# Sums of the expert output moved behind the list work of VectorE

**Profiler page.** One profiled execution on the slowest core, in us unless ns is written; L12 is line 12 of the kernel. 1 busy time (PEld: TensorE's weight loads), 2 busy tenths in 40 slices (PEclk: granted clock), 3 DMA queues, 4 the chain that ended last, 5 costly groups with the idle time before them and its releaser, 6 DMA issues.

```text
span 1054.8 us, 18513 instructions
## 1 busy us (share of the span) xinstructions
PE 1022.3 (97%) x6782; PEld 904.4 (86%) x6782; DVE 744.7 (71%) x1640; ACT 792.1 (75%) x1238; POOL 475.0 (45%) x422
## 2 busy tenths in 40 slices
PE   7899999999998999999999999999999999999998
PEld 6778888888877888899889998889989888998897
DVE  5688999898877888985456656466465655557656
ACT  4668888888577887777778777788786787877773
POOL 2124423323344444445554455554445555444574
PEclk9999999999999999999999999999999999999999
DMA  8066867433238554445645636846557566377863
GB/s 264 7 135 186 218 176 163 126 76 81 67 109 129 124 152 136 121 121 144 153 97 131 162 81 147 210 112 171 126 121 204 100 155 145 82 228 221 273 180 123
DMA packets 149947, 151.82 MB, mean 144 GB/s; under 512 B 62048, under 2 KB 137440, under 8 KB 146912
## 3 DMA queue, kind: packets, MB, share of 16 engines
q1 hardware_dynamic: 116016, 105.09, 32.9%
q0 software_dynamic: 33024, 44.75, 23.7%
q10 hardware_dynamic: 816, 0.79, 0.2%
HBM read 89.45 MB, written 52.76 MB: 135 GB/s over the span
## 4 chain that ended last, share of the span: by engine, by line
PE 75%; DVE 10%; ACT 8%; issue 5%; DMA 2%; POOL 1%; DVEq 0%; ACTq 0%; POOLq 0%
PE psum L2020 32%; PE psum L1990 24%; PE psum L1808 8%; PE psum L1916 4%; PE psum L1827 2%; PE psum L1938 1%; DVE place L422 1%; DVE st L1285 1%; PE psum L440 1%; ACT xf L1144 1%; DVE hs L1349 1%; ACT w L1189 1%; DMA w_raw<-ffn_rows 1%; DVE w_raw L1541 1%; DVE hit L220 1%
## 5 line engine op out<-in xcount | busy, mean ns | idle before, releaser
L2020 PE MATMUL psum<-xT,w 128*128 128x512 f32 x1536 | 366.4, 396 | 1.6 <-DVE xT L1578 1.3
L1990 PE MATMUL psum<-w,hidT 128*128 128x256 f32 x3072 | 358.2, 277 | 1.2 <-DVE hidT L1598 1.1
L1990 PEld LDWEIGHTS psum<-w,hidT 128*128 128x128 f32 x3072 | 355.0, 188 | 3.6 <-DVE hidT L1598 1.6
L1001 POOL DMA_INDIRECT ffn_rows<-rows_y,idx_cur x120 | 229.5, 1912 | 284.0 <-issue 234.9
L2020 PEld LDWEIGHTS psum<-xT,w 128*128 128x128 f32 x1536 | 285.5, 189 | 62.7 <-DVE xT L1578 1.7
L1598 DVE TENSOR_TENSOR hidT<-hf,hidT 128x512 fp32r<-128x512 f32 x256 | 175.6, 689 | 163.5 <-ACT hidT L1262 163.2
L1258 ACT ACTIVATE hf<-psum 128x512 f32<-128x512 f32 x256 | 152.9, 597 | 64.8 <-PE psum L2020 44.5
L462 POOL DMA_INDIRECT rows_in<-x_rows,idx_cur x128 | 132.0, 1032 | 82.8 <-DVE idx_cur L433 47.1
L1262 ACT ACTIVATE hidT<-hf 128x512 fp32r<-128x512 f32 x256 | 161.8, 632 | 8.1
L1160 ACT ACTIVATE rows_y<-psum,g_cur 128x256 f32<-128x256 f32 x124 | 51.6, 467 | 83.6 <-PE psum L1990 83.6
L422 DVE TENSOR_TENSOR place<-row_id,slot_u 128x1024 bf16<-128x1024 bf16 x64 | 76.3, 1222 | 1.1
(11 more groups left out here) (210 smaller groups left out, 1210.5 us busy)
## 6 DMA issues: line engine op xcount, KB each, us to landing
w_raw<-in_L_ffn_w SPq DMA_DIRECT2D x30, 1024.0 KB, 7.0
normalised_rows<-rows_in SPq DMA_DIRECT2D x20, 512.0 KB, 3.0
rows_q<-normalised_rows SPq DMA_DIRECT2D x80, 128.0 KB, 3.9
x_rows<-x SPq DMA_DIRECT2D x16, 516.0 KB, 3.8
x_buf<-in_L_attn_x SPq DMA_DIRECT2D x16, 512.0 KB, 5.8
ffn_rows<-scratch SPq DMA_DIRECT2D x8, 1024.0 KB, 8.0
x_buf<-bias_bc POOLq DMA_DIRECT2D x16, 512.0 KB, 7.1
scratch<-x_rows SPq DMA_DIRECT2D x13, 512.0 KB, 8.3
```

The costliest lines, as they stand in the source:

```text
L1001: pool.indirect_dma_start(acc_dram[b], bass.IndirectOffsetOnAxis(ap=idx_cur[u % 4][:, t:t + 1], axis=0), rows_y[u % 2][:, t, :], None, com ...
L1990: ins = pe.matmul(y_tile(u, t), hidT[qs][:, k, t * P:(t + 1) * P], w2_s[n % 2][qm][:, k, :], start=(x_ == 0), stop=(x_ == len(terms) - 1))
L2020: ins = pe.matmul(h_bank(u, m), w1_s[n % 2][qs][:, k, m * P:(m + 1) * P], xT[qm][:, k, :], start=(x_ == 0), stop=(x_ == len(terms) - 1))
```

**Old kernel.**

| what | value |
|---|---|
| time, median of 3 | 1058.97 us |
| profiled execution: time, span | 1056.64 us, 1054.8 us |
| PE busy | 1022.3 us (97%) |
| DVE, ACT busy | 744.7 us (71%), 792.1 us (75%) |
| granted clock of TensorE, 956.08 to 969.00 us (layer 1 of unit 28) | 0.87 |
| granted clock, 982.20 to 993.80 us (layer 1 of unit 29) | 1.00 |
| one multiply, one add of a sum on DVE | 1.22 us each |
| loads of sums, issue to landing (1010 to 1024 us) | 5.9 us median |
| DVE idle ahead of the first low half of unit 30 | 9.45 us |

**Computes.**

```python
h = _layernorm(x) * (1 + ca) + sa
x = x + ga * recurrence(h)                        # 4 batches x 2048 tokens x 256
h = _layernorm(x) * (1 + cb) + sb
probs = softmax(h @ gate_w)                       # 8 experts
g, m = top_k(probs.T, 512)                        # per batch and expert
y = gelu(h[m] @ w1[e]) @ w2[e]                    # 256 -> 1024 -> 256
out = zeros.at[m].add(g * y).astype(bfloat16)     # summed over experts, rounded once
x = x + gb * out
```

**Modification.**

`finish_sum` is cut into its multiply (`gate_sum`) and its add (`add_sum`). In a unit with sums, VectorE first makes slots and both halves of the places of the unit two ahead, and the low halves of weights. Then come the first two sums (all four in unit 31), and the third and fourth stand between low halves: a multiply after `lo` 1 and 3, an add after `lo` 2 and 4. Batch 2 is summed in unit 30, no longer in unit 29.

```diff
-        FINISH_IN = {3: NU - 4, 2: NU - 3, 1: NU - 1}
+        FINISH_IN = {3: NU - 4, 2: NU - 2, 1: NU - 1}
...
-                def finish_sum(k):
+                def gate_sum(k):
                     dve.wait_ge(o_16, k + 1)
                     dve.tensor_tensor(acc_of(k), acc16[k % GB][:], gb_bc[...].to_broadcast([P, TT, D]), ALU.mult).then_inc(o_pd, 1)
+                def add_sum(k):
                     dve.wait_ge(o_pd, k + 1)
                     dve.wait_ge(o_x1[k % SR], 16 * (k // SR + 1))
                     dve.tensor_tensor(res_of(k), acc_of(k), res_of(k), ALU.add).then_inc(o_r, 1)
+                def finish_sum(k):
+                    gate_sum(k)
+                    add_sum(k)
...
                     rows_lo(u)
                     keep_gates(u)
-                    for k in sums[:1]:
-                        finish_sum(k)
...
                     if v:
                         slots_of(dve, v)
                         places_of(dve, v, 0)
-                    for k in sums[1:2]:
-                        finish_sum(k)
                     bits_later(n[0], n[1])
                     if v and not late:
                         places_of(dve, v, 1)
-                    for k in sums[2:3]:
-                        finish_sum(k)
...
-                    for k in sums[3:]:
-                        finish_sum(k)
...
+                    for k in sums if u == NU - 1 else sums[:2]:
+                        finish_sum(k)
                     if u in DIRECT:
                         rows_of_out(u)
                     if v and u >= EARLY:
                         keep_list(dve, v)
                     for m in range(KH):
                         lo(u, m)
+                        if len(sums) > 2 and u < NU - 1 and m in (1, 3):
+                            gate_sum(sums[2 + m // 2])
+                        if len(sums) > 2 and u < NU - 1 and m in (2, 4):
+                            add_sum(sums[1 + m // 2])
```

**Outcome.** Change in run time: -0.77%.

The changed kernel takes 1051.32 us (median of 4 runs, 1050.25 to 1052.03) where the kernel before takes 1059.00 us beside it (4 runs, 1058.11 to 1060.92): 7.7 us less, ratio 0.9923, 95% interval 0.9909 to 0.9938. The profiled execution took 1050.25 us (span 1048.5 us) against 1056.64 us (1054.8 us), 6.4 us less.

A forecast was written before the change was run, and what follows sets the result against it. TensorE was taken to bound the second half, standing still only for VectorE's second half of `place`. Gains 3.1 + 2.55 + 1.6 + 1.2 = about 8.5 us, less 3.5 us, net 5 us: 1054.0 us, range 1050.8 to 1057.0.

The forecast's parts named there:

- The four units with one sum: Units finishing one sum of batch 0: VectorE makes that sum before `place`; TensorE's wait of 3.1 us in all goes.
- Unit 28: Unit with four sums of batch 3: 2.55 us wait for `place` and 1.6 us of slower layer 1 both go.
- Unit 29: Unit with batch 2's sums: 0.80 us wait and about 0.4 us in layer 1 go, 1.2 us together.
- Unit 31: Last unit: batch 1's loads issue behind batch 2's stores, sums come about 4 us later, an estimated 3.5 us lost.
- The way to a slower kernel: Last unit waits over 9 us for late loads and the clock falls again: about 1062 us; chance of slower 0.06.

**Why the prediction was nearly right, and where it was off.**

The main cause of the 7.7 us: VectorE now makes `place`, the operand of the list matmuls that stand ahead of layer 1 in a unit, before it finishes the sums of a batch's expert outputs, so TensorE no longer waits for `place` in the units (one expert on 512 rows) that finish sums. With only the new order, batch 2 still summed in unit 29, the kernel took 1049.67 us against 1057.17 us before (ratio 0.9931, interval 0.9912 to 0.9950); with only the move of batch 2 it took 1057.26 us (1.0001, interval 0.9991 to 1.0011). The order makes the gain, the move alone shows none.

The prediction was 8.5 us gained, 3.5 us lost in the last unit, 5 us net, 1054.0 us with a range of 1050.8 to 1057.0 us. Its direction held, and the range held 1051.32 us, 0.5 us above its lower end; the likeliest time was 2.7 us too high. Part of that closeness is luck: the gain was put 2.1 us too low and the loss 0.6 us too low, and the two errors offset each other in part. Step by step:

**The four units with one sum: predicted 3.1 us, measured 4.9 us.** This is the term that was mis-sized. The prediction took the idle time that the trace puts down to `place`, 0.78 us each. The stretch with these units is 4.89 us shorter, 1.23 us a unit, and with the sum moved in these four units alone it is 4.90 us shorter (1053.48 us, ratio 0.9955, interval 0.9938 to 0.9973). In unit 14 of the kernel before the row shows why:

```profile
633.70 0.35 PE L440 MATMUL psum<-vals_u,place 128*128 128x8 bf16 x8
634.83 0.36 PE L440 MATMUL psum<-vals_u,place 128*128 128x8 bf16 x8 [0.78 <-DVE place L422]
635.05 11.25 PE L2020 MATMUL psum<-xT,w 128*128 128x512 f32 x48
```

After, the same unit has one row of 16 list matmuls, 0.56 us long, at 633.54, in a run that was 0.13 us behind until there (unit 8's layer 1 at 499.51, before 499.38). So the first half of the list, which needs the first half of `place`, had come 0.29 us late as well (633.70 - 633.41), with no idle time put down to it; 0.78 us is the named wait, and the rest, 0.16 us, lies between two short groups of matmuls against one. On VectorE the order shows in the same unit, first before, then after:

```profile
629.34 1.23 DVE L1541 TENSOR_TENSOR scratch<-acc,gb_bc 128x1024 f32<-128x1024 bf16 x1 [1.53 <-ACT acc L1168]
632.41 2.36 DVE L422 TENSOR_TENSOR place<-row_id,slot_u 128x1024 bf16<-128x1024 bf16 x2
```

```profile
628.52 2.36 DVE L422 TENSOR_TENSOR place<-row_id,slot_u 128x1024 bf16<-128x1024 bf16 x2
633.07 1.22 DVE L1541 TENSOR_TENSOR scratch<-acc,gb_bc 128x1024 f32<-128x1024 bf16 x1
```

`place` is 3.9 us sooner, which lies in the predicted 2.4 to 5 us, but not for the sum alone: ahead of the sum VectorE had stood 1.53 us for ScalarE, which rounds it, and that wait, which the prediction did not name, is now out of the way of `place` too. In unit 28 the second half of `place` is 6.7 us sooner, counted from layer 1 of unit 27; what goes beyond TensorE's wait is worth nothing.

**Unit 28: predicted 2.55 us of wait and 1.6 us of slow clock, measured 2.59 and 1.59 us.** After, layer 1 of that unit takes 11.25 us at a granted clock of 1.00, and it took 12.84 us at 0.87. The 0.87 is a mean of the two levels of 1.2 and 2.4 GHz: behind TensorE's 2.55 us of standing still the granted clock was 0.50 from 957.00 to 960.00 us, and 1.00 again from 961.00 us. The Trainium skill, "TensorE: Matmul & The Clock Gate", section "Part 1: The HAM clock gate", has the same two levels and a clock that falls after idle time; the rows agree.

**Unit 29: predicted 1.2 us, measured 1.5 us** (from layer 1 of unit 28 to that of unit 30 3.08 us are gained, less the 1.59 us of the clock). Of the two parts, the 0.80 us of wait is in the row that the prediction names, and the 0.4 us in layer 1 is not: in the trace before, layer 2 starts 11.63 us after that layer 1 (993.83 - 982.20), where it is 11.09 us in unit 27 (941.09 - 930.00), so that part was 0.54 us.

**Unit 31: predicted a new wait of 3.5 us, measured 4.14 us.** The mechanism was in the main the forecast one: the loads of batch 1 stand behind the stores of batch 2 in SyncE's program and left 9.45 us after unit 30's first low half, which is VectorE's part of a split fp32 operand (predicted some 10 us, before 3.5 us). The reason given for the 10 us, that the third store has to land before the last load of rows, did not hold them up: SyncE's last wait ahead of these loads was 2.6 us for VectorE's add of the fourth sum, and the load of rows left right behind the fourth store. What the prediction had not seen is that the loss has two halves. With unit 30's four sums all ahead of the low halves the kernel took 1047.82 us (ratio 0.9911, interval 0.9895 to 0.9928) and its last unit was still 1.9 us longer than before. With batch 2 moved and nothing else changed, the last unit was 2.0 us longer. In both, the indirect adds of batch 1 took 6.6 to 6.9 us to land where they took 3.9 us, beside the stores of batch 2 and the loads of x, and the loads of batch 1 waited 0.9 and 1.4 us for these adds; the loads then took 9.3 and 9.0 us where they took 5.9 us. How much of the 1.9 to 2.0 us belongs to the adds and how much to the longer loads, no run separates. The two sums between low halves cost the other 2.2 us.

With the measured terms, 4.89 + 2.59 + 1.59 + 1.49 - 4.14 = 6.4 us, the difference of the profiled pair (1056.64 and 1050.25 us). The medians differ by 7.7 us; the profiled run of the kernel before lies 1.5 us under the fastest of the four runs beside the changed kernel. The granted clock may have a part in this remainder: of 13 later runs of the kernel before, the nine with a mean of 0.994 or 0.995 took 1056.26 to 1057.80 us and the four with 0.991 to 0.993 took 1058.21 to 1059.09 us, and the profiled one had 0.994. For the four runs beside the changed kernel the clock is not on record, so the remainder stays open.

The way to a slower kernel, loads so late that unit 31 waits over 9 us and the clock falls again, did not come: it gave back 4.1 us, and its granted clock stayed at 1.00 in both halves (1017.10 to 1029.50 and 1029.50 to 1043.40 us).

**What to carry to other kernels.**

In an in-order stream, put first what the bounding engine waits for, and work that only has to be stored later behind it: with the same instructions and no batch moved, order alone gave a ratio of 0.9931 where the whole change gave 0.9923, and the intervals overlap. The idle time that a trace named for such a wait was less than what the wait cost; compare the length of the whole stretch with one of its kind without the wait (0.78 us named and 1.23 us recovered in each single-sum unit; 2.78 us named and 4.14 us lost in the last unit). Moving work later also moves its stores and frees its buffers later: look at what the DMA queue holds behind it, and at what else uses the DMA engines then, before taking the gap in which the work fits as free.

**What the runs showed of the hardware that was not expected.**

The same 2.55 us of standing still (2.56 us in one run) ahead of layer 1 of unit 28 cost unlike amounts of clock: with batch 2 moved alone the layer took 12.71 us, in the kernel before 12.84 us (0.87 in both), and with only the single-sum units changed 13.91 us at 0.79, against 11.25 us at 1.00. In the kernel before the granted clock was still 1.00 while TensorE stood (953.20 to 956.08 us) and 0.50 from 957.00 to 960.00 us; in that last run it fell while TensorE stood (a mean of 0.86 from 950.00 to 952.90 us) and was 0.50 from there to 958.00 us. The layer 2 behind it took 11.47 us in that last run and 11.06 or 11.07 us in the others, at a granted clock of 1.00, so the clock is not what made it longer; the cause is not known.

In the last unit TensorE stood 1.09, 0.45 and 1.24 us within some 11 us, and the granted clock stayed at 1.00. The unit is 4.14 us longer, though the named waits make 2.78 us: the rest, 1.36 us, is again time around the waits that no row names.
